# One-hot matrices from a stored index, read back over 64 partitions and compared in place; key spreading moved to ScalarE

**Trace summary.** One profiled execution on the slowest core, in us unless ns is written; L12 is line 12 of the kernel. 1 busy time (PEld: TensorE's weight loads), 2 busy tenths in 40 slices (PEclk: granted clock), 3 DMA queues, 4 the chain that ended last, 5 costly groups with the idle time before them and its releaser, 6 DMA issues.

```text
span 340.6 us, 13524 instructions; the slowest of 8 cores (335.2 to 340.6 us)
## 1 busy us (share of the span) xinstructions
PE 293.5 (86%) x5247; PEld 235.4 (69%) x5247; DVE 265.1 (78%) x783; ACT 239.4 (70%) x626; POOL 201.1 (59%) x423
## 2 busy tenths in 40 slices
PE   2999999997977898877997998998999998887681
PEld 1687667785867787776886886987779766654330
DVE  1466369796848494878699988789999999899994
ACT  2055678885788995989998798877998766554221
POOL 1940039986634819376757464778575476798532
PEclk9999999998599996989999999899999999997956
DMA  6500023331101010010101001000000000000000
GB/s 143 150 4 4 4 76 98 76 93 44 48 23 30 4 34 19 3 51 2 48 5 48 5 4 49 3 2 3 2 2 2 3 3 10 9 0 11 0 23 15
DMA packets 12694, 9.78 MB, mean 29 GB/s; under 512 B 1337, under 2 KB 12297, under 8 KB 12634
## 3 DMA queue, kind: packets, MB, share of 16 engines
q1 hardware_dynamic: 12634, 8.94, 10.0%
HBM read 5.29 MB, written 0.52 MB: 17 GB/s over the span
## 4 chain that ended last, share of the span: by engine, by line
PE 46%; DVE 29%; issue 10%; DMA 5%; ACT 5%; SPq 2%; POOL 2%; POOLq 0%; ACTq 0%; DVEq 0%
PE banks L1071 10%; PE banks L812 5%; PE banks L1056 5%; DVE rmax L1518 3%; PE banks L928 2%; DVE stat L1541 2%; SPq L723 2%; DMA pack<-in_pack 2%; PE banks L955 2%; PE banks L938 2%; ACT arena L1329 2%; PE banks L905 2%; PE banks L1132 2%; DVE hbuf L1551 2%; PE banks L1113 2%
## 5 line engine op out<-in xcount | busy, mean ns | idle before, releaser
L1329 ACT ACTIVATE arena<-banks 128x512 bf16<-128x512 f32 x80 | 45.0, 608 | 6.9 <-PE banks L1056 4.5
L1071 PE MATMUL banks<-arena 128*64 128x64 bf16 x1920 | 38.2, 199 | 5.9 <-issue 4.9
L1071 PEld LDWEIGHTS banks<-arena 128*64 128x64 bf16 x1920 | 35.2, 114 | 9.7 <-issue 8.1
L1872 POOL TENSOR_TENSOR slab<-slab,rmax 128x256 f32<-128x256 f32 x64 | 37.4, 614 | 7.0 <-DVE rmax L1518 7.0
L1860 POOL TENSOR_SCALAR rstd<-mv 128x1 f32<-128x1 f32 x56 | 12.4, 221 | 46.6 <-DVE mv L1542 44.6
L1861 POOL TENSOR_TENSOR rstd<-rstd,mhalf 128x1 f32<-128x1 f32 x56 | 31.6, 564 | 4.7
L1884 POOL TENSOR_TENSOR arena<-slab,hbuf 128x320 f32<-128x320 f32 x32 | 26.4, 858 | 11.9 <-ACT slab L1340 7.7
L1896 POOL TENSOR_TENSOR arena<-slab,mix 128x320 f32<-128x320 f32 x32 | 23.5, 774 | 16.2 <-DVE mix L1667 16.2
L1276 ACT ACTIVATE x<-hbuf,mv,rstd 128x128 f32<-128x128 f32 x48 | 23.7, 502 | 13.1 <-POOL mv L1865 12.8
L1340 ACT COPY slab<-banks 128x320 f32<-128x320 f32 x64 | 26.6, 434 | 7.8 <-PE banks L1071 6.8
L1056 PE MATMUL banks<-arena,spread 81*128 81x128 f16 x320 | 27.1, 232 | 2.7 <-ACT arena L1329 0.9
(11 more groups left out here) (247 smaller groups left out, 802.7 us busy)
## 6 DMA issues: line engine op xcount, KB each, us to landing
pack<-in_pack SPq DMA_DIRECT2D x10, 200.0 KB, 2.5
arena<-arena SPq DMA_DIRECT2D x16, 96.0 KB
arena<-arena SPq DMA_DIRECT2D x16, 94.5 KB
pack<-in_pack SPq DMA_DIRECT2D x1, 568.5 KB, 6.5
x<-in_x SPq DMA_DIRECT2D x2, 256.0 KB, 4.2
slab<-in_ctx SPq DMA_DIRECT2D x1, 512.0 KB, 7.5
out<-x SPq DMA_DIRECT2D x8, 64.0 KB, 1.5
pack<-in_pack SPq DMA_DIRECT2D x1, 464.5 KB, 5.4
```

The costliest lines, as they stand in the source:

```text
L1071: mm = pe.matmul(ps[b * S:(b + 1) * S, k * 64:(k + 1) * 64], onehot[t][:, n % 4 * NK + k, b * S:(b + 1) * S], rhs, start=(part == 0), stop ...
L1329: act.activation(onehot[t][:, at:at + 4, :].rearrange("p n q -> p (n q)"), ps, ACT.Relu).then_inc(did[f"g0_hot{u}"], 1)
L1872: ins = pool.tensor_tensor(by_head[:, at], by_head[:, at], spread(rmax[t][:, at], 2, S), ALU.subtract)
```

**Timings so far.**

| | before |
|---|---|
| time, median of 3 runs | 341.67 us (341.27 to 341.78) |
| the profiled execution | 342.87 us, span of the slowest core 340.6 us |
| spans of the 8 cores | 335.2 to 340.6 us, granted clock 0.936 to 0.955 |
| TensorE busy | 293.5 us (86%) |
| VectorE busy | 265.1 us (78%) |
| ScalarE busy | 239.4 us (70%) |
| GpSimd busy | 201.1 us (59%) |
| DMA | 9.78 MB, queue busy 10% of 16 engines |

**Computes.**

```python
off = (Qp @ Woff.T + boff)
loc_x = mod(ref + off + loc, sign_lens)          # per query, head, point
ix = ((loc_x / (M - 1) * 2 - 1 + 1) * M - 1) / 2  # M = 64 keys
i0 = floor(ix);  i1 = i0 + 1;  dx = ix - i0
sk = 0.5 * ((1 - dx) * gather_pad0(K, i0) + dx * gather_pad0(K, i1))   # 16 heads x 5 points
sv = 0.5 * ((1 - dx) * gather_pad0(V, i0) + dx * gather_pad0(V, i1))
ctx = softmax(sum(Q / sqrt(8) * sk)) weighted sum of sv
```

**Change tried.** The spreading matmuls (`spread_idx`) and the Relu evictions (`onehots` on ScalarE) go, with the constant they needed. The turned index (80 x 128, float16) is stored to memory by DMA; two DMA pairs per tile read 20 rows of it into each of 64 + 64 partitions, and VectorE compares them in place with the partition's own key number. The second half's one-hot matrices have one buffer for all tiles. The sampling matmuls are the same but for where they read. `a1_kbd` and `a2_kbd` move from VectorE to ScalarE, one piece per head. `COST`, `LEAD` and `DEFER` have new values, so every engine's order differs.

```diff
-LATE_LOADS = [("spread", 0, 20 * P)] + slices(3, 400) + slices(4, 400)
+LATE_LOADS = slices(3, 400) + slices(4, 400)
-                  ("a1_k", PE, ["a1_xTc"], "M a1_k"), ("a1_kbd", DVE, ["a1_k"])]
+                  ("a1_k", PE, ["a1_xTc"], "M a1_k"), ("a1_kbd", ACTE, ["a1_k"])]
-                  ("a2_k", PE, ["c_xTc", "f0_add"], "M a2_k"), ("a2_kbd", DVE, ["a2_k"])]
+                  ("a2_k", PE, ["c_xTc", "f0_add"], "M a2_k"), ("a2_kbd", ACTE, ["a2_k"])]
-    *[s for h in range(2) for u in range(5) for s in (
-        (f"g0_eq{5 * h + u}", PE, ["g0_idxTc"] + [f"g0_sam{n}" for n in range(4 * h)], f"M g0_eq{5 * h + u}"),
-        (f"g0_hot{5 * h + u}", ACTE, [f"g0_eq{5 * h + u}", "g0_table"]))],
+    ("g0_idxs", SP, ["g0_idxTc"]),
+    ("g0_wide0", SP, ["g0_idxs", "g0_table"]), ("g0_hot0", DVE, ["g0_wide0"]),
+    ("g0_wide1", SP, ["g0_idxs"]), ("g0_hot1", DVE, ["g0_wide1"]),
...
+                def store_index(t):
+                    sp.wait_ge(*done("g0_idxTc", t))
+                    sp.dma_start(idx_rows[t], idxT[t]).then_inc(idx_stored[t % G_SLOTS], 16)
+
+                def widen_index(c, t):
+                    sp.wait_ge(idx_stored[t % G_SLOTS], 16 * (t // G_SLOTS + 1))
+                    if c == 0:
+                        sp.wait_ge(table_filled[t % G_SLOTS], 64 * (t // G_SLOTS + 1))
+                    elif t:
+                        for n in range(4, HP):
+                            sp.wait_ge(*filled(f"g0_sam{n}", t - 1))
+                    for h, r in on_partition_halves():
+                        rows = idx_rows[t, 40 * h + 20 * c:40 * h + 20 * c + 20, :].rearrange("m q -> (m q)")
+                        sp.dma_start(onehot[t][c][r, :].bitcast(F16), rows.partition_broadcast(S)).then_inc(
+                            wide1_loaded if c else wide0_loaded[t % G_SLOTS], 16)
...
-                    for c in range(2):
-                        mm = pe.transpose(ps[0:81, c * P:(c + 1) * P], idx[t][:, c, :], ident)
-                    mm.then_inc(full, 1)
-                def spread_idx(u, t):
...
-                    for i in range(4):
-                        half, n = divmod(4 * u + i, 20)
-                        mm = pe.matmul(ps[:, i * P:(i + 1) * P], spread_w[:, n * P:(n + 1) * P], idxT[t][:, half, :],
-                                       start=True, stop=True)
-                    mm.then_inc(full, 1)
+                    pe.transpose(ps[0:NS, 0:P], idx[t], ident).then_inc(full, 1)
...
+                def keys_wide(t):                      # on ScalarE
...
+                    for c in range(2):
+                        for h in range(2):
+                            ins = act.activation(kbd_wide[t][:, c, h, :], ps[:, c * P:(c + 1) * P], ACT.Copy, scale=half2[:, h:h + 1])
+                    ins.then_inc(did["a1_kbd"], 1)
+                def context_keys_by_head(t):           # on ScalarE
...
+                    for h in range(4):
+                        ins = act.activation(kbd[t][:, h, :], ps[:, 0:P], ACT.Identity, scale=W["within4"][:, h:h + 1],
+                                             bias=a2_bkm[:, h:h + 1])
+                    ins.then_inc(did["a2_kbd"], 1)
...
-                def onehots(u, t):                     # on ScalarE
...
-                    act.activation(onehot[t][:, at:at + 4, :].rearrange("p n q -> p (n q)"), ps,
-                                   ACT.Relu).then_inc(did[f"g0_hot{u}"], 1)
...
-                    dve.tensor_tensor(idx[t][:, :, 40:80], i0, i0, ALU.mult)
+                def onehots(c, t):                     # on VectorE
+                    dve.wait_ge(*((wide1_loaded, 32 * (t + 1)) if c else (wide0_loaded[t % G_SLOTS], 32 * (t // G_SLOTS + 1))))
+                    dve.tensor_scalar(onehot[t][c], onehot[t][c].bitcast(F16), float(S // 2), W["query_pos"], ALU.add,
+                                      ALU.is_equal).then_inc(did[f"g0_hot{c}"], 1)
```

More of the change, by code:

```diff
@@ L135 @@
     ("g0_abs", ACTE, ["g0_index"]), ("g0_hat", ACTE, ["g0_abs"]),
-    *[s for h in range(2) for u in range(5) for s in (
-        (f"g0_eq{5 * h + u}", PE, ["g0_idxTc"] + [f"g0_sam{n}" for n in range(4 * h)], f"M g0_eq{5 * h + u}"),
-        (f"g0_hot{5 * h + u}", ACTE, [f"g0_eq{5 * h + u}", "g0_table"]))],
+    ("g0_idxs", SP, ["g0_idxTc"]),
+    ("g0_wide0", SP, ["g0_idxs", "g0_table"]), ("g0_hot0", DVE, ["g0_wide0"]),
+    ("g0_wide1", SP, ["g0_idxs"]), ("g0_hot1", DVE, ["g0_wide1"]),
     *[s for n in range(HP) for s in (
-        (f"g0_sam{n}", PE, [f"g0_hot{5 * (n // 4) + u}" for u in range(5)], f"M g0_sam{n}"),
+        (f"g0_sam{n}", PE, ["g0_hot0", "g0_hot1"][:n // 4 + 1], f"M g0_sam{n}"),
         (f"g0_samc{n}", ACTE, [f"g0_sam{n}"]))],
@@ L239, in all_steps @@
         steps[("a2_qm", t)][2].append(("w_bias", 0))
+        steps[("a2_kbd", t)][2].append(("w_bias", 0))
         steps[("a1_k", t)][2].append(("w_upc", 0))
@@ L258, in all_steps @@
         steps[("a2_k", t)][2].append(("w_load", LAST_LOAD[4]))
-        steps[("g0_eq0", t)][2].append(("w_load", 0))
+        if t:
+            steps[("g0_wide1", t)][2].extend((f"g0_sam{n}", t - 1) for n in range(4, HP))
     for t in range(SUMMED_BY_POOL, TILES):
@@ L274 @@
            "w_bv": "w_bvc", "w_bo": "w_boc", "w_down": "w_downc", "w_up": "w_upc"}
-READ_BY.update({f"g0_eq{n}": f"g0_hot{n}" for n in range(10)} | {f"g0_sam{n}": f"g0_samc{n}" for n in range(HP)})
+READ_BY.update({f"g0_sam{n}": f"g0_samc{n}" for n in range(HP)})
 for _l in ("a0", "a1", "a2"):
@@ L283 @@
 COST = {
-    "p_xT": (879, 1061), "p_qk": (859, 1023), "p_sq": (863, 1037), "p_bias": (239, 399), "p_sk": (1725, 1966),
-    "r": (1929, 2076), "rt": (873, 1037), "a0_s": (1024, 1094), "w_lenT": (214, 283), "a0_v": (361, 452),
-    "w_qT": (202, 273), "a0_pT1": (437, 600), "a0_pT0": (437, 600), "w_cnT": (133, 223), "w_off": (572, 642),
[11 rows of a table removed]
-    "p_sqc": (598, 682), "w_len": (5255, 5340), "r_cb": (1203, 1288), "a0_vc": (610, 554), "w_cn": (1240, 1325),
[6 rows of a table removed]
-    "f1_add": (742, 828), "p_xTc": (476, 586), "p_own": (577, 687), "p_skc": (1033, 1143), "r_ca": (959, 1073),
[13 rows of a table removed]
-    "w_zero": (5304, 5337), "w_css": (515, 557), "w_table": (1439, 1474), "a0_qm": (571, 612), "a0_sub": (2286, 2326),
[5 rows of a table removed]
[L325 to L329, removed]
+    "p_xT": (1024, 1114), "p_qk": (859, 1021), "p_sq": (847, 1106), "p_bias": (303, 505), "p_sk": (1746, 1969),
+    "r": (1911, 2020), "rt": (923, 1037), "a0_s": (1015, 1094), "w_lenT": (213, 283), "a0_v": (281, 452),
+    "w_qT": (202, 272), "a0_pT1": (437, 601), "a0_pT0": (437, 600), "w_cnT": (152, 223), "w_off": (480, 570),
[9 rows of a table added]
+    "p_sqc": (598, 680), "w_len": (3811, 4926), "r_cb": (1203, 1288), "a0_vc": (582, 550), "w_cn": (1015, 1152),
[6 rows of a table added]
+    "f1_add": (738, 823), "p_xTc": (476, 586), "p_own": (578, 688), "p_skc": (1031, 1141), "r_ca": (964, 1074),
[11 rows of a table added]
+    "p_emb": (1227, 1204), "a0_xb": (850, 894), "w_zero": (5293, 5327), "w_css": (526, 561), "w_table": (1385, 1420),
[6 rows of a table added]
+    "w_downc": (148, 258), "w_up": (1037, 1127), "w_upc": (476, 586), "a0_lift": (1130, 1218), "a0_max": (1126, 1209),
+    "a2_lift": (1131, 1214), "a2_max": (1103, 1207), "a2_sub": (2283, 2325), "f1_y": (1723, 1885),
+    "f1_mix": (1208, 1293), "w_bx": (807, 883), "w_bv": (210, 281), "w_bvc": (156, 266), "w_bo": (325, 488),
+    "w_boc": (194, 278), "f1_sum": (3243, 3284), "f1_mix_all": (2387, 2475), "w_load": (150, 2500),
+    "g0_idxs": (100, 2300), "g0_wide0": (200, 5000), "g0_wide1": (200, 5000),
 }
@@ L424 @@
 TABLE_LOAD = 1283
-LEAD = 4050
+LEAD = 1332
 FIRST = {"r": 2500}
 DEFER = {
-    "p_xT": -26215, "p_xTc": -22600, "p_sq": -25398, "p_sqc": 26667, "p_sk": -30000, "p_skc": 30000, "p_sel": -30000,
-    "p_bias": -26615, "p_biasc": -17845, "p_wide": 30000, "p_emb": 30000, "p_qk": -29708, "p_own": -1886, "r": -30000,
-    "r_ca": -16732, "r_cb": 3500, "w_len": -383, "w_lenT": -9106, "w_css": -30000, "w_cn": 30000, "w_cnT": -19342,
-    "w_cnc": 27262, "w_qT": 3054, "w_off": -689, "w_offc": 16051, "w_down": -29896, "w_downc": -3428, "w_up": 318,
-    "w_upc": -27937, "w_bx": 30000, "w_bv": 3480, "w_bvc": -5258, "w_bo": 4345, "w_boc": -30000, "w_load": 35,
-    "w_zero": -1083, "w_half": 8080, "w_bias": 9883, "w_table": 28086, "c_xT": 30000, "c_xTc": -4386, "rt": -30000,
[29 rows of a table removed]
+    "p_xT": 29757, "p_xTc": -437, "p_sq": -30000, "p_sqc": 28500, "p_sk": -29282, "p_skc": 820, "p_sel": 3128,
+    "p_bias": -28665, "p_biasc": -30000, "p_wide": -12079, "p_emb": -30000, "p_qk": -30000, "p_own": -3474,
+    "r": -28648, "r_ca": -12021, "r_cb": 12232, "w_len": 30000, "w_lenT": -13345, "w_css": -623, "w_cn": 26234,
+    "w_cnT": 16163, "w_cnc": 8608, "w_qT": -30000, "w_qTc": -13487, "w_off": -3154, "w_offc": -6540, "w_down": -30000,
+    "w_downc": -28414, "w_up": 2254, "w_upc": 15909, "w_bx": 6201, "w_bv": -30000, "w_bvc": -13533, "w_bo": 3547,
```

(87 more changed lines are left out.)

14 lines of the change are left out of this document (removed), and 122 rows, old and new, of tables (COST, DEFER).

**Estimate beforehand.** TensorE was taken to bound the deformable attention, then VectorE from 80 us on (221 us busy, TensorE 195). Of 27 + 3 us freed on TensorE, 12 us were counted as gain: 329.5 us, range 321 to 339.

**After the run.** Slower: a run takes 2.6% more time than it did.

The changed kernel takes 350.01 us (349.62 to 351.23, 4 runs) against 341.47 us of the kernel before beside it (340.61 to 341.78): ratio 1.026, 95% interval 1.0228 to 1.0293. It is 8.5 us slower; 12 us less was forecast.

A forecast was written before the change was run, and what follows sets the result against it.

The forecast's parts named there:

- deformable attention's stretch: Roughly 80 to 240 us, where TensorE works 87% of the time, ScalarE 85%, VectorE 79%; TensorE was said to set it.
- the sum: From 80 us on: TensorE frees 27 + 3 us, VectorE becomes the limit, and 12 us of the 30 are gained.
- its own rule: From 80 us on, the limiting engine keeps idle gaps of 10 to 15%; VectorE would be busy 221 us of 261.
- TensorE's 27 us: The 320 removed spreading matmuls of the deformable attention: 27.1 us busy, with 2.7 us idle before them.
- VectorE's comparison: In the deformable attention, 16 new VectorE operations over 2,560 two-byte elements, taken at 1 us each, 16 us in all.
- the reduction's pace: VectorE's nearest earlier row, 1,280 elements in 1.47 us; at that pace a comparison costs 2.95 us, all 47 us.
- ScalarE's relief: ScalarE loses 80 evictions, 45.0 us, takes key spreads of some 20 us, falls by about 25 us, stays off the path.
- The round trip: The deformable attention's index through memory: 8 to 10 us, 0.65 MB loaded a tile, mostly hidden by three tiles in flight.
- the five spreads: The old spreading of the index in the deformable attention, put at about 6 us against 8 to 10 through memory.
- The strongest way to be slower: Slow comparisons add 36 us net to VectorE, 252 us of 261; with gaps 350 us. Chance of slower overall 0.11.

**Why the prediction was wrong.**

The prediction said that TensorE sets the deformable attention's stretch, that taking 30 us of work and idle from it lets the stretch run shorter, and that VectorE's added work leaves 12 us of gain: 329.5 us. Measured were 350.01 us, 1.026 of before.

**The step that failed is the sum: that work taken off the fullest engine of the stretch shortens it, by 12 us of the 30.** The sampling did not end earlier. Its last product starts at 226.1 us before and 226.9 us after, in spans of 340.6 and 348.5 us.

**The main cause of the loss is that the new order of the engines' lists leaves more work behind the sampling: 121.6 us in place of 114.5, which is 7.1 of the 7.9 us between the spans.** There one cross attention and one latent attention more have their softmax to come (8 of 8 and 6 of 8 on VectorE in place of 7 and 5), with some 80 TensorE products more. Every engine here works its list strictly in order, so a free engine does not take the next tile's attention forward. That this part belongs to the order is shown by the runs. The new path put into the old order (with the key spreads on VectorE) leaves 114.3 to 114.7 us behind the last sampling product, by core, like the kernel before (114.1 to 115.3). The new order leaves 121.3 to 122.4 us, with the comparisons cut to a twentieth (1.0147 of the kernel before), with the wait for the index removed as well (1.0245), and with comparisons and three quarters of the key spreads cut (1.0167). That last kernel has some 13 us less for VectorE and 15 us less for ScalarE than the changed one, 27 us of products less for TensorE than the kernel before, and is still slower than the kernel before. The places of the key spreads count in it too: moved by hand to ScalarE in the old order they lengthen the part behind to 120.3 to 121.2 us, put back by hand on VectorE in the new order to 126.0 to 127.0 us.

The order is not a cost apart from the new path. In the old order that path took 376.3 us, in a single run, with the last sampling product at 260.0 us: the new order brings it back to 226.9 us and pays 7 us behind it. The old path in the new order was not tried.

**Why the sampling gained nothing stays open.** The last product starts at 220.6 to 226.4 us on the eight cores before and 222.3 to 226.9 us after. The beginning came later. From the last index operation of tile 0 (tiles are counted from 0) to the start of its first comparison it is 13.0 us after; to the start of its first one-hot eviction it was 4.6 before. The first sampling product starts 2.6 us later (91.9 and 89.3), and the tile's last sum on VectorE starts at 120.3 us in place of 114.4. From there to the last sum of tile 7 it is 121.4 us in place of 126.2, some 52 to 54 us for three tiles: the freed work bought less than 5 us of pace, and the late beginning took it. Along this stretch the chain that ended last has moved: of the 136 us from 90 us to the last sampling product some 90 are TensorE's and 9 VectorE's before; some 50 are TensorE's and 45 VectorE's after. So TensorE did set the stretch before, as the prediction said, though over the whole span its share of the chain is 46%, not most of it. Three slots and a long chain over all engines are a likely reason for the pace, as tile 3's table starts on VectorE 3.6 us behind tile 0's last sum before (117.91 and 114.35 us) and 5.1 us after (125.42 and 120.32). That was argued from the traces and not tested; nor was the traffic of the wide loads with their one buffer for the second half, which stood in every run of the new path, tested as a cause.

**The sum by its own rule.** VectorE at 221 us with gaps of 10 to 15% gives 246 to 260 us from 80 us on, a gain of anything from 1 to 15 us; 12 was taken from near the top without a reason. Measured, VectorE is busy 227.5 of 268.5 us there, gaps of 15%. That fits the rule, but VectorE's fullness does not set the time: with some 13 us of comparisons taken away the kernel gained only 4.

**TensorE's 27 us.** They left the trace, but TensorE's busy time fell by 12.4 us only, from 293.5 to 281.1; the sampling products alone, the same in number, take 42.7 us in place of 38.2. Between 80 us and the last sampling product it is busy 18.9 us less while its granted clock falls from 0.92 to 0.81; in the 40 us from 120 us on the clock is 0.59, where 1.0 is 2.4 GHz and half of it 1.2 GHz, and TensorE is busy 26.7 us of 40. The Trainium skill (TensorE: Matmul & The Clock Gate, What's actually happening) gives the same two levels, the lower for an idle array; the trace agrees. The prediction had nothing on this. It is part of where the gain went. It does not explain the longer part behind the sampling, where the clock is 0.93 before and 0.92 after. With 320 unread products put back the clock rose to 0.83 and 0.90 in the two stretches from 120 to 200 us (0.59 and 0.82 without them), and the kernel took 1.059 of before; as these products took 33.3 us themselves, what the clock alone costs the sampling is not shown.

**VectorE's comparison** was taken at 1 us; it measured 0.94 (15.1 us for 16). Here the prediction was right, and so it was to leave aside the reduction's pace, by which one would take 2.95 us. The Trainium skill (VectorE: DVE Perf Modes, the perf-mode tier table) lists 693 ns for 2,048 bf16 elements; the rows show 854 ns at the least for 2,560, in keeping with it. But VectorE's total rose by 12.5 us and not by 5, as other small operations grew, about half of that in the index chain: two of its operations that took 281 and 235 ns on average before take 436 and 447. Some of them grow where GpSimd's long products run beside them; the rest was not traced. With the comparisons cut the kernel was at 1.015 in place of 1.026, so they cost some 4 us.

**ScalarE's relief** was put at 25 us and was 16.4. A piece of a key spread takes 374 and 462 ns, not 300, but the spreads come to 21.2 us as forecast (20); the removed 45.0 us leave a difference of 23.8. Two more table loads take 2.6 us of it; other steps did not grow. The rest is that records of neighbouring instructions overlap: the busy times of ScalarE's groups add up to 271.5 us before and 247.2 after, its total is 239.4 and 223.0. ScalarE's share of the chain that ended last rose from 5% to 11%, but no time hung on the spreads: cut to a quarter, they gave nothing back (1.0167 against 1.0147, intervals that overlap). On their own in the old order, where ScalarE still has its 45.0 us of one-hot evictions, they cost 13 us (1.0399), so the forecast had this part right only together with the other.

**The round trip.** 8 to 10 us were forecast for it, against about 6 for the five spreads. From the last index operation to the first comparison's start it is 11.3 to 14.6 us in the changed kernel. That is longer than forecast, yet taking away the wait for the index gave no time back: with small comparisons as well the kernel took 1.0245 of before, with small comparisons alone 1.0147. The new order had made room for most of this latency, as the same path in the old order shows (376.3 us, with 28.6 us of waits for the comparison). The loads' own flight stayed in all these runs, and in one tile it is on the chain that ended last, with 5.4 us of landing (163.84 us).

**The strongest way to be slower** was named as a slow comparison, 350 us. The comparison was not slow, so that the time came out there is chance. The figure was too low for its own condition as well: 252 us of VectorE with gaps of 10 to 15% are 280 to 296 us, and with the 80 us ahead of them 360 us or more.

**What to carry to other kernels.**

Where engines work long lists in a fixed order, the removal of work is worth only what the new order makes of it: count on no gain until you can say what the freed engine would do instead. Look for a marker in the middle (here the last sampling product), and compare the time ahead of it and the work left behind it; that separates a stage's own pace from what was done beside it. Moving the key spreads between engines in a tuned order cost 1.9% in one direction and 4.0% in the other, so such an experiment measures the fit of the order as much as the steps. Work cut out of one kernel with its lists kept, as with the comparisons here, leaves the order out of the measurement.

**What the runs showed of the hardware.**

VectorE's small operations on SBUF slow down beside GpSimd's. Four in a row of the changed kernel (L1623 to L1626) with GpSimd's products of the same time, and the shorter ones before and after them (start, us taken):

```profile
138.81 0.24 DVE L1622 TENSOR_TENSOR mix<-mix 128x80 f32<-128x80 f32 x1
139.09 0.86 DVE L1623 TENSOR_SCALAR mix<-mix,lens 128x80 f32<-128x80 f32 x1
139.13 2.90 POOL L1889 TENSOR_TENSOR arena<-slab,mix 128x320 f32<-128x320 f32 x4
...
139.98 0.72 DVE L1624 SCALAR_TENSOR_TENSOR mix<-mix,lens 128x80 f32<-128x80 f32 x1
140.73 0.64 DVE L1625 TENSOR_SCALAR mix<-mix 128x80 f32<-128x80 f32 x1
141.41 0.68 DVE L1626 TENSOR_SCALAR mix<-mix 128x80 f32<-128x80 f32 x1
142.12 0.23 DVE L1627 TENSOR_SCALAR arena<-mix 128x80 f32<-128x80 f32 x1
```

The same four take 0.26, 0.30, 0.20 and 0.20 us from 84.31 us on, beside GpSimd's operations of 1 and 64 columns. The Trainium skill (SBUF — State Buffer, Who interferes with whom) says that a tensor_scalar of VectorE can hold the port pair that it shares with GpSimd, and waits for it; the trace agrees for the three tensor_scalars. The index chain of this tile, on which TensorE waits, is 1.9 us longer than that other one for it.

Two broadcast loads of 320 KB into 64 partitions each land in 4.8 and 6.4 us (medians), beside 6.7 us for a pack of 568.5 KB. They go out in pairs, so some 640 KB are under way together: reading the same rows for every partition took about as long as reading a like number of different bytes.
